# A Mamba and expert block on one core: skip term, one scan and the readout sums placed elsewhere, and a layer norm's scaling given to ScalarE

### What is the reference?

```python
def _layernorm(x, axis=-1, eps=1e-05):
    m = jnp.mean(x, axis=axis, keepdims=True)
    v = jnp.var(x, axis=axis, keepdims=True)
    return (x - m) / jnp.sqrt(v + eps)
...
    # Mamba block, per batch item: 512 rows, 128 model channels, 256 inner channels, 16 states
    xz = hidden_states @ in_proj_w.T
    x, z = jnp.split(xz, 2, axis=-1)
    x_conv = depthwise causal convolution of x, 4 taps, + conv_b
    x_bld = silu(x_conv)
    dt, Bm, Cm = jnp.split(x_bld @ x_proj_w.T, [dt_rank, dt_rank + n], axis=-1)
    delta = jax.nn.softplus(dt @ dt_w.T + dt_b)
    A = -jnp.exp(A_log)
    def step(h, inp):
        dA = jnp.exp(d_t[..., None] * A)
        h = h * dA + (d_t * u_t)[..., None] * b_t[:, None, :]
        y_t = jnp.einsum('bdn,bn->bd', h, c_t)
    y = ys + x_bld * D
    return (y * silu(z)) @ out_proj_w.T
...
    # mixture of experts: 8 experts, the top 2 of the softmax, and one shared expert
    h1 = gelu(einsum('td,edh->teh', flat, rw1) + rb1)
    mixed = einsum('ted,te->td', einsum('teh,ehd->ted', h1, rw2) + rb2, weights)
    return shared_out + mixed
...
    x = L0_attn_hidden_states                      # 8 x 512 x 128, f32
    h = _layernorm(x, axis=-1) * (1 + ca) + sa     # the first layer norm
    x = x + ga * mamba(h)
    h = _layernorm(x, axis=-1) * (1 + cb) + sb
    x = x + gb * moe(h)
```

### What does the change do?

- The skip term (`skip = du * D`, two ACT instructions) is issued at the fourth step of the expert loop (`j == 3`), and not behind it; for item 0 it is issued early and goes into another buffer (`gT_mix`), since `skip` is in use there.
- The scan of unit 4 is issued ahead of `split_h2` and `logits` of the experts, and not behind them.
- PE's sum of unit 12 leaves the end of the slot and comes behind the first half of the next slot's convolution; units 13 and 14 come behind the second half, and unit 15 behind `x_proj`. The transpose of the experts' rows (`acc_transpose`) then follows directly on the last `mix_add`.
- The normalising step of the first layer norm, `(x - mean) * rstd` in four DVE instructions of 128 x 128, becomes four ACT instructions `x * rstd + shift` in the expert loop (`j == 1`); DVE makes `shift = -mean * rstd` in one instruction of 128 x 4.
- The decays of items with even and odd index count on two semaphores.

```diff
--- before.py
+++ after.py
@@ -114,6 +114,7 @@
         bn = sb("bn", [P, NT, 6])
         mean_var = sb("mean_var", [P, 2, NT, 2])
         rstd = sb("rstd", [P, 2, NT])
+        shift = sb("shift", [P, NT])
         router_stats = sb("router_stats", [P, 2 * NT + 1])
         rmax, rsum = router_stats[:, 0:NT], router_stats[:, NT:2 * NT]
         pace = router_stats[:, 2 * NT:2 * NT + 1]
@@ -181,6 +182,7 @@
         stats_done = sem("stats_done")
         rstd_eps = sem("rstd_eps")
         rstd_done = sem("rstd_done")
+        shift_done = sem("shift_done")
         xhat_done = sem("xhat_done")
         xT_done = sem("xT_done")
         h_done = sem("h_done")
@@ -200,7 +202,7 @@
         skip_done = sem("skip_done")
         du_done = sem("du_done")
 
-        decay_done = sem("decay_done")
+        decay_done = [sem(f"decay_done{p}") for p in range(2)]
         input_done = sem("input_done")
         scan_done = sem("scan_done")
         read_done = sem("readout_done")
@@ -247,6 +249,10 @@
 
         block = ctx.enter_context(nc.Block())
 
+        def skip_rows(b):
+
+            return gT_mix[:, :].rearrange("p (q t) -> p q t", q=Q) if b.i == 0 else skip
+
         def units_after(b, u):
 
             return b.i * UN + (u + 1)
@@ -463,7 +469,8 @@
                 for q in range(Q):
                     for t in range(NT):
                         last = nc.tensor.matmul(Y[q][:, t * P:(t + 1) * P],
-                                                skip[:, q, t * P:(t + 1) * P], ident[:, :],
+                                                skip_rows(b)[:, q, t * P:(t + 1) * P],
+                                                ident[:, :],
                                                 start=(t == 0), stop=False, is_transpose=True,
                                                 skip_group_check=True)
                 last.then_inc(skip_acc, 1)
@@ -657,14 +664,16 @@
                 if n:
                     conv_in(n, 0)
                 if a:
+                    y_add(a, UN - 4)
+                if n:
+                    conv_in(n, 1)
+                if a:
                     y_add(a, UN - 3)
-                if n:
-                    conv_in(n, 1)
-                if a:
                     y_add(a, UN - 2)
+                if n:
+                    x_proj(n)
+                if a:
                     y_add(a, UN - 1)
-                if n:
-                    x_proj(n)
                 if a:
                     g_transpose(a, n)
                 if b:
@@ -712,7 +721,7 @@
                             mix_add(a, j)
                     if m and u == 10:
                         x_transpose(m, n, a)
-                    if b:
+                    if b and u < UN - 3:
                         y_add(b, u - 1)
                 if a:
                     acc_transpose(a)
@@ -773,7 +782,14 @@
                     k = pair * NG + first + s
                     last = nc.scalar.activation(decay[:, r, s, 1:L], delta[:, b.p, q, 1:L], ACT.Exp,
                                                 scale=a_neg[:, q, k:k + 1])
-                last.then_inc(decay_done, 1)
+                last.then_inc(decay_done[b.p], 1)
+
+            def normalise(n):
+                act.wait_ge(shift_done, n.i + 1)
+                for t in range(NT):
+                    last = nc.scalar.activation(x_sb[:, t, :], x_sb[:, t, :], ACT.Identity,
+                                                scale=rstd[:, 0, t:t + 1], bias=shift[:, t:t + 1])
+                last.then_inc(xhat_done, 1)
 
             def h_rows(n):
                 act.wait_ge(xT_done, n.i + 1)
@@ -798,10 +814,11 @@
 
             def skip_term(n):
 
-                act.wait_ge(delta_done, Q * n.i + Q)
+                if n.i > 0:
+                    act.wait_ge(delta_done, Q * n.i + Q)
                 for q in range(Q):
                     act.wait_ge(xb_done, Q * n.i + q + 1)
-                    nc.scalar.activation(skip[:, q, :], du[:, n.p, q, :], ACT.Identity,
+                    nc.scalar.activation(skip_rows(n)[:, q, :], du[:, n.p, q, :], ACT.Identity,
                                          scale=vec[:, ROW_D + q:ROW_D + q + 1]).then_inc(skip_done, 1)
 
             def z_gate(n):
@@ -934,13 +951,20 @@
                     weights_out(a)
                 if n:
                     softplus_log(n)
+                if n and n.i == 0:
+                    load_exp_table(n)
+                    skip_term(n)
                 if b:
                     decays(b, AHEAD + 2)
                 for j in range(DOWNS - 1):
                     if b:
                         decays(b, AHEAD + 3 + j)
+                    if n and n.i > 0 and j == 3:
+                        skip_term(n)
                     if n and j in (4, 5):
                         decays(n, j - 4)
+                    if m and j == 1:
+                        normalise(m)
                     if m and j == 6:
                         h_rows(m)
                     if a:
@@ -951,7 +975,6 @@
                     mix_scaled(a, DOWNS - 1)
                     acc_rows(a)
                 if n:
-                    skip_term(n)
                     for u in range(3, AHEAD):
                         decays(n, u)
                     if n.i == 0:
@@ -1024,11 +1047,11 @@
 
             def xhat(n):
                 dve.wait_ge(rstd_done, n.i + 1)
-                for t in range(NT):
-                    last = nc.vector.tensor_scalar(x_sb[:, t, :], x_sb[:, t, :],
-                                                   mean_var[:, 0, t, 0:1], rstd[:, 0, t:t + 1],
-                                                   ALU.subtract, ALU.mult)
-                last.then_inc(xhat_done, 1)
+                if n.i > 0:
+                    dve.wait_ge(xhat_done, n.i)
+                nc.vector.scalar_tensor_tensor(out=shift[:, :], in0=mean_var[:, 0, :, 0],
+                                               scalar=-1.0, in1=rstd[:, 0, :], op0=ALU.mult,
+                                               op1=ALU.mult).then_inc(shift_done, 1)
 
             def make_delta(n):
 
@@ -1069,7 +1092,7 @@
                                         ALU.mult).then_inc(input_done, 1)
 
             def scan(b, u):
-                dve.wait_ge(decay_done, units_after(b, u))
+                dve.wait_ge(decay_done[b.p], (b.i // 2) * UN + u + 1)
                 if not (isinstance(b.i, int) and b.i == 0 and u < STATE_RING):
                     dve.wait_ge(yacc_done, units_after(b, u - STATE_RING))
                 dve.wait_ge(input_done, units_after(b, u))
@@ -1206,11 +1229,11 @@
                     x1hat(a)
                 if b:
                     scan_input(b, 4)
+                    scan(b, 4)
                 if a:
                     split_h2(a)
                     logits(a)
                 if b:
-                    scan(b, 4)
                     scan_input(b, 5)
                     scan(b, 5)
                 if a:
```

More of the change, by code:

```diff
@@ L659, in slots @@
                 if a:
-                    y_add(a, UN - 3)
+                    y_add(a, UN - 4)
                 if n:
@@ L663, in slots @@
                 if a:
+                    y_add(a, UN - 3)
                     y_add(a, UN - 2)
-                    y_add(a, UN - 1)
                 if n:
                     x_proj(n)
+                if a:
+                    y_add(a, UN - 1)
                 if a:
```

### Where does the old version spend its time?

One profiled execution on the slowest core, in us unless ns is written; L12 is line 12 of the kernel. 1 busy time (PEld: TensorE's weight loads), 2 busy tenths in 40 slices (PEclk: granted clock), 3 DMA queues, 4 the chain that ended last, 5 costly groups with the idle time before them and its releaser, 6 DMA issues.

```text
span 759.5 us, 9754 instructions
## 1 busy us (share of the span) xinstructions
PE 625.6 (82%) x3662; PEld 490.2 (65%) x3662; DVE 589.6 (78%) x669; ACT 497.0 (65%) x893; POOL 322.5 (42%) x172
## 2 busy tenths in 40 slices
PE   6547369997899969996999969996999758996897
PEld 4214245877477945885577936795487747795776
DVE  4477999796989969896989788996988699794300
ACT  3557643899278954898288945897289904871363
POOL 1025455353644635443543545443534464563000
PEclk9868559999799989998899989997999957997599
DMA  6503334133431325123421423231422343210000
GB/s 199 224 1 128 110 139 169 57 110 113 138 129 57 112 81 186 55 112 112 154 113 55 157 90 134 80 123 76 148 105 95 128 138 112 81 46 15 0 1 15
DMA packets 26369, 77.80 MB, mean 102 GB/s; under 512 B 2817, under 2 KB 17234, under 8 KB 18130
## 3 DMA queue, kind: packets, MB, share of 16 engines
q1 hardware_dynamic: 25842, 76.75, 27.9%
q10 hardware_dynamic: 480, 0.43, 0.2%
HBM read 74.55 MB, written 2.62 MB: 102 GB/s over the span
## 4 chain that ended last, share of the span: by engine, by line
PE 58%; ACT 23%; DVE 9%; issue 5%; POOL 3%; DMA 1%; POOLq 0%; DVEq 0%; ACTq 0%
PE psum L477 11%; PE psum L633 11%; PE psum L504 8%; ACT decay L774 6%; ACT gT_mix L869 4%; PE psum L601 4%; DVE state L1076 3%; PE psum L602 3%; PE psum L603 3%; POOL state L403 3%; ACT h L903 3%; DVE psum L1067 3%; PE psum L643 2%; PE psum L549 2%; PE psum L528 2%
## 5 line engine op out<-in xcount | busy, mean ns | idle before, releaser
L403 POOL TENSOR_TENSOR state<-state,bc 128x1024 f32<-128x1024 f32 x128 | 302.4, 2363 | 355.8 <-DVE psum L1067 354.8
L1076 DVE TENSOR_TENSOR_SCAN state<-decay,psum 128x1024 f32<-128x1024 f32 x128 | 292.2, 2283 | 19.5 <-PE psum L477 4.2
L477 PE MATMUL psum<-ident,state 128*128 128x128 f32 x1024 | 149.3, 296 | 73.2 <-POOL state L403 73.2
L477 PEld LDWEIGHTS psum<-ident,state 128*128 128x128 f32 x1024 | 129.2, 153 | 94.9 <-POOL state L403 81.3
L774 ACT ACTIVATE decay<-delta,a_neg 128x511 f32<-128x511 f32 x256 | 167.1, 728 | 30.7 <-DVE state L1076 28.5
L1067 DVE TENSOR_TENSOR psum<-bc,du 128x1024 f32<-128x1024 f32 x128 | 157.6, 1231 | 5.0 <-DVE state L1076 0.5
L633 PE MATMUL psum<-down_w,h 128*128 128x128 f32 x1024 | 125.3, 276 | 0.0
L633 PEld LDWEIGHTS psum<-down_w,h 128*128 128x128 f32 x1024 | 119.2, 192 | 6.1 <-issue 6.1
L903 ACT ACTIVATE h<-psum,vec 128x512 f32<-128x512 f32 x144 | 97.0, 688 | 15.6 <-PE psum L603 14.2
L869 ACT ACTIVATE gT_mix<-psum,w 128x128 f32<-128x128 f32 x256 | 74.0, 387 | 25.0 <-PE psum L643 17.6
L504 PE MATMUL psum<-h_sb,conv_in_wT 128*128 128x512 f32 x128 | 66.5, 671 | 17.0 <-ACT z_silu L813 17.0
(11 more groups left out here) (137 smaller groups left out, 633.1 us busy)
## 6 DMA issues: line engine op xcount, KB each, us to landing
bc<-bc_rows SPq DMA_DIRECT2D x64, 1024.0 KB, 4.7
x_sb<-_attn_hidden_states_dram SPq DMA_DIRECT2D x9, 256.0 KB, 2.8
out_dram<-out_sb SPq DMA_DIRECT2D x8, 256.0 KB, 2.4
x<-_attn_hidden_states_dram SPq DMA_DIRECT2D x7, 256.0 KB, 3.1
h<-in_L_ffn_rw_dram SPq DMA_DIRECT2D x1, 1024.0 KB
bc_rows<-rows SPq DMA_DIRECT2D x8, 64.0 KB, 1.6
h<-in_L_wmod_dram ACTq DMA_DIRECT2D x1, 384.0 KB
h<-in_L_attn_in_proj_w_dram SPq DMA_DIRECT2D x1, 256.0 KB, 4.4
```

Source lines behind the costliest of these rows:

```text
L403: pool.tensor_tensor(state[:, u % STATE_RING, :, :], state[:, u % STATE_RING, :, :], bc[:, pair % BC_RING, 1, first:first + NU, :], ALU.mu ...
L477: last = nc.tensor.matmul(Y[q][:, t * P:(t + 1) * P], state[:, u % STATE_RING, s, t * P:(t + 1) * P], ident[:, :], start=False, stop=(u in ...
L1076: nc.vector.tensor_tensor_scan(state[:, u % STATE_RING, :, :].rearrange("p n t -> p (n t)"), decay[:, u % DECAY_RING, :, :].rearrange("p n ...
```

### How fast was the old version?

| | before |
|---|---|
| time, median of 3 runs | 754.61 us (753.71 to 760.47) |
| profiled execution: its time, its span | 761.24 us, 759.5 us |
| PE busy | 625.6 us (82%) |
| DVE busy | 589.6 us (78%) |
| ACT busy | 497.0 us (65%) |
| POOL busy | 322.5 us (42%) |
| mean granted clock of TensorE | 0.891 of full speed |

### What happened to the run time?

New time over old: 0.9578, so faster.

| | before | after |
|---|---|---|
| time, median | 755.97 us (753.71 to 760.47, 4 runs) | 724.5 us (723.7 to 725.6, 4 runs) |
| span of the profiled execution | 759.5 us | 723.1 us |
| mean granted clock of TensorE | 0.891 | 0.935 |
| DVE busy | 589.6 us | 575.9 us |
| ACT busy | 497.0 us | 508.6 us |

The ratio is 0.9578, with a 95% interval from 0.9528 to 0.9627: the kernel is 4.2% faster. The prediction said 727 us.

The account below looks back on a forecast made before the run. A loop through PE, ACT and DVE, not one busy engine, was taken to set the slot's end. Net 8.2 - 2.1 - 0.4 - 1.7 = 4.0 us a slot, 28 us in 7 slots: 727 us, 80% between 713 and 742.

Parts of the forecast that it names:

- The detour: Slot's end, experts' rows on ACT to next convolution on PE: wait for the late skip term goes, convolution about 8.2 us earlier.
- The gate 2.1 us later: After the convolution: unit 15 is summed only behind the 1.85 us input projection, so the gate starts some 2.1 us later.
- The expert loop 1.3 to 2 us longer on ACT: Skip term (1.33 us) and four normalising instructions (about 1.2 us) join ACT's loop; gaps absorb half or less of the latter.
- DVE's savings mostly off the loop: DVE, further ahead, will wait in delta for ACT's logarithm and before the gate, so its savings largely don't shorten the slot.
- 1.8 us a slot saved: On DVE: the normalising step with its wait goes, (8.9 + 5.2) / 8 = 1.8 us a slot.
- 4.0 us a slot net: Whole slot: detour's gain less losses at gate, unit 4's scan and expert loop, 4.0 us a slot, 28 us in 7 slots.
- the term for unit 4's scan ahead of h_lo: The 2.28 us scan replaces a 2.0 us wait before h_lo: experts' first matmul up to 0.4 us later.
- The slower end: ACT, loaded in the expert loop, delays decays and mixing by 9 us a slot; kernel ends near 764 us; little room given.
- The clock: TensorE at the convolution: shorter PE idle time may hold the clock up (4.89 us in the slow case); no gain priced.

### Why was the prediction right, and where a term was off?

**The main cause.** The skip term was ACT's last work of a slot, behind the expert loop, and DVE waited 5.7 us in each slot before it could overwrite `du`. Behind that stood the scans of units 13 to 15. The readout of unit 12 stood too, although its scan had ended at 349.4 us: a semaphore holds a readout on GpSimd until DVE has made the input of the next unit. PE stood for this readout 7 us in each slot, ahead of the experts' transpose and the next convolution. Three lines of the timelines before, one each of DVE, POOL and PE (start us, us, instruction, idle before and releaser):

```profile
355.00 1.23 DVE L1056 TENSOR_TENSOR du<-du,delta 128x1024 f32<-128x1024 f32 x1 [5.63 <-ACT skip L804]
```

```profile
357.50 2.34 POOL L403 TENSOR_TENSOR state<-state,bc 128x1024 f32<-128x1024 f32 x1 [8.11 <-DVE psum L1067]
```

```profile
359.89 1.97 PE L477 MATMUL psum<-ident,state 128*128 128x128 f32 x8 [6.97 <-POOL state L403]
```

Moved four steps into the loop, with the other three parts as before, the skip term took the kernel from 755.44 to 723.39 us; put back alone in the changed kernel, it took it from 724.5 to 752.52 us. The gain of the whole change, 31.5 us, is that of this one part. The decays' two semaphores were in both of these kernels; in the second they stand without the early skip term, and there at most 3 us of the gain are left for them and the other parts. Whether the stand would also go if only the readout's wait for the next input were dropped was not tried.

**The detour (experts' rows on ACT to the next convolution on PE), predicted 8.2 us a slot shorter: right.** From the start of the rows to the start of the convolution it was 9.75 us in one slot before (352.96 to 362.71) and 1.40 us after (342.68 to 344.08), 8.35 us less. But the prediction laid this to the change as a whole, and the diff invites the reading that PE's new order of sums removes the stand. It doesn't: with the sums in their old places and the skip term early, the readout of unit 12 was there before PE asked for it, and the kernel took 718.87 us.

**The gate 2.1 us later, counted from the convolution, because unit 15 is summed behind the input projection: right in kind, near in size partly by luck.** The gate started 10.99 us after the convolution's start and now 12.39, 1.4 us later. Two things that the term left out nearly cancel. The sum of unit 12, which the detour counts as gone from ahead of the convolution, now stands behind its first half: with the projection (1.84 us) and this fourth sum (about 1 us) PE has 2.9 us more to do before the gate. And the convolution's first half took 3.44 us where it had taken 4.89, by TensorE's clock, as below: 1.45 us less. The new order is a cost here: with PE's sums alone put back, at a granted clock of 1.00 in both, the gate starts 1.85 us sooner after the experts' rows, and the kernel took 5.6 us less.

**The expert loop 1.3 to 2 us longer on ACT: right, 1.5 us.** From the weight rows (ACT's copy of the experts' weights, at the loop's start) to the experts' rows it was 28.66 us in one slot (408.31 to 436.97) and is 30.20 (312.48 to 342.68). Four normalising instructions (1.54 us on the chain that ended last) and the skip term (1.36 us) came in, 2.9 us in all, and half of that did not lengthen the loop. ACT was idle 1.8 us in this stretch before and 0.8 us after, so its gaps took up about 1 us.

**DVE's savings mostly off the loop: right in effect, wrong in one term.** The prediction counted 1.8 us a slot saved by taking the normalising step from DVE, of which its wait for `rstd` is 0.65. That wait stayed: DVE now has it ahead of `shift`, 5.2 us in 8 waits as before. The work fell from 8.9 us to the 1.3 us of `shift`, 0.95 us a slot. DVE was busy 13.7 us less in all, and its waits for ACT's logarithm grew by 15.0 us and for the gate by 6.7 us. With the step back on DVE the kernel took 720.16 us, 4.3 us less, though what TensorE's clock takes in some slots and not in others is as large; the firmer number is ACT's stretch from the weight rows to the experts' rows, 29.04 us with the step back on DVE against 30.20.

**The term that was mis-sized: 4.0 us a slot net.** Between the two profiled executions it was 5.5 us, 33 us in six slots and not 24; between the medians the whole gain was 31.5 us against the 28 predicted, as the profiled execution before took 761.24 us, more than the median. In the slot followed above it was 6.07 us (84.01 to 77.94). Of the 2.1 us that this is above 4.0, 0.7 are the gate's term. Another 0.6 are the term for unit 4's scan ahead of h_lo, set at a loss of 0.4 us: from the gate to the experts' first matmul it was 17.87 us and is 17.67. From there to the weight rows, a stretch for which the sum had no term, it is 0.5 us shorter. The detour and the loop give the rest, 0.3. With unit 4's scan alone put back the time stayed at 723.34 us.

**The slower end.** The prediction's 764 us for it doesn't follow from its terms: 9 us a slot lost against the detour's 8.2 alone give 760 us (7 x 0.8 above 754.6), and with the two losses of 2.1 and 0.4 us beside them 778 us. No run came near it.

**The clock.** The prediction named TensorE's clock and gave it no price. In the kernel before, this is the granted clock during PE's stand and after it, in three stretches of one slot (columns as in the list of stretches: us, PE, PEld, DVE, ACT and POOL busy, granted clock, DMA share, GB/s):

```profile
353.00:360.00 7.00, 0.11 (x1) 0.11 (x2) 4.84 (x4) 4.49 (x8) 2.34 (x1) 0.66 0.02 7
360.00:364.00 4.00, 4.00 (x14) 3.18 (x15) 3.83 (x3) 2.64 (x4) 2.35 (x1) 0.50 0.00 0
364.00:368.00 4.00, 4.00 (x13) 1.94 (x12) 3.87 (x4) 0.29 (x1) 2.36 (x1) 0.81 0.36 100
```

0.50 is 1.2 GHz. Behind the stand PE's sum of unit 12 took 1.97 us and the convolution's first half 4.89. In the same place after the change the clock is whole, 2.4 GHz, and they take 0.87 and 3.44 us:

```profile
343.00:348.00 5.00, 4.58 (x18) 2.61 (x19) 4.83 (x5) 4.98 (x8) 3.44 (x2) 1.00 0.01 2
```

It isn't so in every slot: the clock was 0.50 from 264 to 267 us of the changed kernel, in a slot that lasted 79.6 us where its neighbours last 77.9, though PE had stood only 1.4 and 0.8 us just before. Over the whole span the mean granted clock rose from 0.891 to 0.935. The clock is the smaller part: with the skip term alone put back the convolution's first half took 3.60 us in the timeline, as in the changed kernel's, and the mean clock was 0.924, and the kernel still took 752.52 us.

### What carries over to other kernels?

Ask of each late, cheap instruction what it frees: here 1.3 us of ACT work that only reads a buffer held up the engine that writes it, and through it a third and a fourth. Once such a root is gone, measure the companions one by one. In this kernel taking back one of the three made it 5.6 us faster, taking back another 4.3 us, and the third nothing; work had been moved to ACT, which then set the slot, off DVE, which waited 2.6 us a slot for it. Parts of this kind need not add up: all three left out at once, the kernel took 723.39 us, no less than with all of them in (724.5). What a part is worth depends on which engine the others have left without slack; that this is the reason here is argued from the waits and the chain, not shown. And totals alone do not settle such differences here, since a fall of TensorE's clock costs 1.5 to 1.7 us in a slot and comes in some slots and not in others: compare stretches at the same clock.

### What did the runs show of the hardware?

**A DVE instruction's own time can hold a wait.** h_lo, one subtraction of 128 x 512 with both inputs in SBUF, takes 0.69 us where no GpSimd readout runs beside it. Its median was 667 ns in the changed kernel and 1161 ns before, and it took up to 1.90 us. DVE's and POOL's timelines in the kernel with unit 4's scan put back:

```profile
372.48 1.89 DVE L1203 TENSOR_TENSOR h_lo<-h,h_hi 128x512 fp32r<-128x512 f32 x1 [1.09 <-ACT h_hi L901]
```

```profile
371.47 2.35 POOL L409 TENSOR_TENSOR state<-state,bc 128x1024 f32<-128x1024 f32 x1 [2.63 <-DVE psum L1090]
```

POOL's readout ends at 373.82 us, and h_lo, begun at 372.48, ends 0.55 us after that. Before the change it is the same: the readout ends at 390.97 and h_lo at 391.52. In all eight kernels each h_lo that met a running readout ended 0.53 to 0.58 us after that readout. So it stood until POOL was done. The Trainium skill, "SBUF — State Buffer", section "SBUF: two separate sides", says that a DVE instruction with two SBUF inputs and a GpSimd instruction that reads SBUF take a shared pair of ports as an exclusive lock, the later one waiting for the whole of the other; these traces agree. In the changed kernel unit 4's scan stands ahead of h_lo, and the readout is all but over (373.53 us) when h_lo begins (373.43). That earned nothing: h_lo begins later, and with the scan ahead of it or put back it ends 17.6 us after the gate.

**The clock differs between slots with the same waits.** With the normalising step on DVE, one slot lasts 76.8 us and the next three 78.3 us, at a granted clock of 1.00 in the one and 0.62 to 0.67 in the others in the 4 us of the experts' first matmuls. With the skip term alone moved, the stretch from the gate to the weight rows takes 34.6 us in slots at a clock of 1.00 and 36.3 us in one at 0.95. A difference of one or two us a slot between two traces should be looked up in the clock before it is given to a part of the change.

**The same step takes longer on ACT than on DVE.** On 128 x 128 an ACT instruction with scale and bias both from columns in SBUF took 488 ns, against 345 ns on DVE; one with the scale alone from a column, reading PSUM, took 407 ns. Four in a row take 1.64 us on ACT and 1.11 us on DVE. The Trainium skill, "ScalarE: Activation LUTs", section "What ACT_TABLE_LOAD costs", gives 280 ns and 0.833 ns an element for one such operand and 93 ns for a second; an estimate from that page is 480 ns, and the trace agrees with 488.
